# Decoder layer on eight cores: one projection, the first cross scores, one small copy and the first key picks are placed otherwise

**Profile.** The page is one execution under the profiler, slowest core; times in us unless marked ns, Lnnn a source line. Parts: engine busy times, 40 slices in busy tenths (PEclk is TensorE's granted clock), DMA queues, the critical chain, the costliest instruction groups (busy, mean ns, idle before and its releaser), DMA issues.

```text
span 204.9 us, 3449 instructions; the slowest of 8 cores (201.6 to 204.9 us)
## 1 busy us (share of the span) xinstructions
PE 183.6 (90%) x1226; PEld 111.8 (55%) x1226; DVE 124.5 (61%) x236; ACT 116.9 (57%) x253; POOL 58.3 (28%) x108
## 2 busy tenths in 40 slices
PE   7999986796989769989998999898899879999994
PEld 2535654454647445555445555434444456799993
DVE  3796499999999998456489871113890244121212
ACT  3678899999667401155566667622707623544450
POOL 6492648994727852218100000000000000000000
PEclk9999999999999999997599999999999999999999
DMA  4862992000000001331200000000000000000000
GB/s 104 179 140 66 387 310 66 0 0 0 0 3 0 0 0 39 50 31 25 51 1 1 4 0 4 0 0 0 3 2 6 0 0 0 3 0 0 2 3 26
DMA packets 5290, 7.72 MB, mean 38 GB/s; under 512 B 2239, under 2 KB 4889, under 8 KB 4889
## 3 DMA queue, kind: packets, MB, share of 16 engines
q1 hardware_dynamic: 4865, 7.30, 14.1%
q10 hardware_dynamic: 408, 0.20, 0.6%
HBM read 6.36 MB, written 0.13 MB: 32 GB/s over the span
## 4 chain that ended last, share of the span: by engine, by line
PE 49%; DVE 18%; issue 7%; ACT 3%; POOL 1%; DVEq 0%; POOLq 0%; ACTq 0%
PE ps L1684 7%; PE ps L1677 7%; PE ps L1203 5%; DVE negm L1096 4%; PE ps L1326 4%; DVE hs L970 4%; PE ps L1526 3%; PE ps L1484 2%; DVE wy L990 2%; PE ps L1534 2%; PE ps L1514 2%; PE ps L1471 1%; DVE negm L1141 1%; PE ps L1540 1%; PE ps L1451 1%
## 5 line engine op out<-in xcount | busy, mean ns | idle before, releaser
L970 DVE TENSOR_TENSOR_SCAN hs<-dA,ps 128x1024 f32<-128x1024 f32 x16 | 36.4, 2278 | 2.9 <-PE ps L1293 2.9
L1203 PE MATMUL ps<-busy 128*128 128x512 bf16 x123 | 35.2, 406 | 1.2 <-DVE dA L917 1.2
L735 ACT ACTIVATE dA<-dts,a_neg 128x255 f32<-128x255 f32 x64 | 27.2, 498 | 4.8 <-DVE hs L970 4.3
L1096 DVE TENSOR_REDUCE negm<-ps 128x1 f32<-128x384 f32 (+1 forms) x32 | 18.7, 620 | 5.9 <-PE ps L1485 5.7
L899 ACT ACTIVATE wy<-ps,cols 128x256 f32<-128x256 f32 x32 | 13.1, 469 | 13.0 <-PE ps L1684 11.3
L1326 PE MATMUL ps<-wy,ident 128*128 128x512 f32 x42 | 20.2, 593 | 0.0
L990 DVE TENSOR_TENSOR wy<-hs,ps 128x1024 f32<-128x1024 f32 x16 | 19.2, 1206 | 0.0
L1203 PEld LDWEIGHTS ps<-busy 128*128 128x128 bf16 x123 | 12.1, 103 | 12.9 <-issue 3.9
L537 POOL TENSOR_TENSOR hs<-uT,bt 128x512 f32<-128x512 f32 x16 | 16.5, 1041 | 5.6 <-DVE uT L1061 5.0
L857 ACT ACTIVATE hs<-ps 128x896 f32<-128x896 f32 x16 | 14.6, 915 | 5.6 <-PE ps L1514 5.5
L1293 PE MATMUL ps<-ident,hs 128*128 128x128 f32 x128 | 16.9, 273 | 0.5 <-POOL hs L537 0.5
(11 more groups left out here) (250 smaller groups left out, 303.8 us busy)
## 6 DMA issues: line engine op xcount, KB each, us to landing
w<-in_w SPq DMA_DIRECT2D x2, 2048.0 KB
mats<-in_mats SPq DMA_DIRECT2D x1, 1028.0 KB, 8.7
k_stack<-parts_k SPq DMA_DIRECT2D x6, 64.0 KB
k_stack<-parts_k SPq DMA_DIRECT2D x9, 38.5 KB
x_tok<-in_x SPq DMA_DIRECT2D x2, 128.0 KB, 2.7
w_in<-in_w_in SPq DMA_DIRECT2D x2, 128.0 KB, 3.3
rows<-in_rows SPq DMA_DIRECT2D x1, 196.0 KB, 9.0
k_stack<-parts_k ACTq DMA_DIRECT2D x3, 64.0 KB
```

Source lines behind the costliest of these rows:

```text
L735: last = nc.scalar.activation(dA[:, order.index((c, p)) % DA_RING, d, n, 1:CH], dts[:, c, d, 1:CH], ACT.Exp, scale=a_neg[:, d, 2 * p + n:2 ...
L970: scanned.by(nc.vector.tensor_tensor_scan(states, dA[:, k % DA_RING, :, :, :].rearrange("p d n t -> p (d n t)"), driven, 0.0, ALU.mult, AL ...
L1096: s_max.by(nc.vector.tensor_reduce(negm[:, h // GH, i, h % GH:h % GH + 1], ps[:, n % MAX_RING, 0:CH + P * (i + 1)].unsqueeze(1), AX.X, ALU ...
L1203: mm(ps[:, bank, :], busy[:, 0:P], busy[:, :], start=True, stop=True)
```

**Timings so far.**

- time, median of 3 (lowest to highest): 205.58 us (205.52 to 206.17)
- the profiled execution's own time; its slowest core's span: 207.08 us; 204.9 us (core 3)
- spans of the other cores: five between 201.6 and 201.9 us, core 4 among them; core 7 203.4 us
- mean granted TensorE clock: 0.983 on core 3, 0.992 on core 7, 1.000 on the six others
- busy share on core 3: TensorE 90%, VectorE 61%, ScalarE 57%, GpSimd 28%

**Task.**

```python
def _mha(xq, xk, xv, Wq, bq, Wk, bk, Wv, bv, Wo, bo, causal):
    q = jnp.einsum('bsd,hde->bhse', xq, Wq) + bq[None, :, None, :]
    k = jnp.einsum('bsd,hde->bhse', xk, Wk) + bk[None, :, None, :]
    v = jnp.einsum('bsd,hde->bhse', xv, Wv) + bv[None, :, None, :]
    scores = jnp.einsum('bhqe,bhke->bhqk', q, k) * scale
    ...
    w = jax.nn.softmax(scores, axis=-1)
    out = jnp.einsum('bhqk,bhke->bhqe', w, v)
    out = out.transpose(0, 2, 1, 3).reshape(out.shape[0], out.shape[2], D)
    return out @ Wo + bo
...
h = _mha(x, x, x, Wq1, bq1, Wk1, bk1, Wv1, bv1, Wo1, bo1, causal=True)
out = _mha(h, encoder_k, encoder_v, Wq2, bq2, Wk2, bk2, Wv2, bv2, Wo2, bo2, causal=False)
```

**Modification.** Five edits. The projection of head group 2 in self-attention comes behind the last products with v and no longer between them. In cross-attention the scores of group 0 are issued ahead of turning the second half's maxima, with five fillers ahead of them where nine stood. The turned second half is copied out of PSUM by VectorE and not by ScalarE, with a semaphore of its own. `pick_k`, by which the first keys are picked, has 128 rows where it had 32, those beyond 32 zero, and the matmuls read all 128 rows of the key parts. The memset that clears `pick_k` and `pick_r` covers 128 partitions.

```diff
-        pick_k = late_bf[0:32, 0:GH * PICK_W].rearrange("p (m c) -> p m c", m=GH)
+        pick_k = late_bf[:, 0:GH * PICK_W].rearrange("p (m c) -> p m c", m=GH)
...
             for a in range(2):
-                sp.wait_ge(nm2_sb.sem, nm2_sb.at(a))
+                if a:
+                    sp.wait_ge(nm2_late.sem, nm2_late.at(1))
+                else:
+                    sp.wait_ge(nm2_sb.sem, nm2_sb.at(0))
                 sp.dma_start(q2_stack[NM_ROW:KEXP, a * H // 2:(a + 1) * H // 2, :], nmT2[:, a, :]).then_inc(nm2_in[a], 16)
...
-                pick_k_sb.by(pool.memset(late_bf[0:96, 0:GH * (PICK_W + 96)].bitcast(FP32), 0.0), "zero")
+                pick_k_sb.by(pool.memset(late_bf[:, 0:GH * (PICK_W + 96)].bitcast(FP32), 0.0), "zero")
...
-            for a in range(2):
-                act.wait_ge(nm2_ps.sem, nm2_ps.at(a))
-                nm2_sb.by(nc.scalar.copy(nmT2[:, a, :], ps[0:PARTS * H // 2, 6 + a, 0:NQ]), a)
+            act.wait_ge(nm2_ps.sem, nm2_ps.at(0))
+            nm2_sb.by(nc.scalar.copy(nmT2[:, 0, :], ps[0:PARTS * H // 2, 6, 0:NQ]), 0)
...
+            dve.wait_ge(nm2_ps.sem, nm2_ps.at(1))
+            nm2_late.by(nc.vector.tensor_copy(nmT2[:, 1, :], ps[0:PARTS * H // 2, 7, 0:NQ]), 1)
             f_x2.by(nc.vector.tensor_tensor(x2[:, :, :], x1[:, T - CT:T, :], row("bo2").unsqueeze(1).to_broadcast([P, CT, D]), ALU.add), "bias")
...
                             last = mm(ps[0:96, bank, chunk(n)], pick_k[:, h, at:at + 96],
-                                      parts[s][0:32, j, :], start=(j == 0), stop=(j == PARTS - 1))
+                                      parts[s][:, j, :], start=(j == 0), stop=(j == PARTS - 1))
...
-                    if step == 2:
+                    if step == (3 if g == G - 2 else 2):
                         project_h(g)
...
                     half = 0 if (a, k) == (1, 6) else 1
                     if half:
-                        keep_busy(9, 7)
+                        keep_busy(5, 7)
+                        cross_scores(0)
                     pe.wait_ge(nm2_split.sem, nm2_split.at((half, "p2")))
...
-                pe.wait_ge(nm2_sb.sem, nm2_sb.at(1))
+                pe.wait_ge(nm2_late.sem, nm2_late.at(1))
...
-            cross_scores(0)
             cross_scores(1)
```

More of the change, by code:

```diff
@@ L355, in decoder_kernel @@
         nm2_ps = sig("nm2_ps", range(2))
-        nm2_sb = sig("nm2_sb", range(2))
+        nm2_sb = sig("nm2_sb", range(1))
+        nm2_late = sig("nm2_late", [1])
         csc_ps = sig("csc_ps", range(G))
@@ L508, in picks_k @@
                 settle()
-                pick_k_sb.by(pool.memset(late_bf[0:96, 0:GH * (PICK_W + 96)].bitcast(FP32), 0.0), "zero")
+                pick_k_sb.by(pool.memset(late_bf[:, 0:GH * (PICK_W + 96)].bitcast(FP32), 0.0), "zero")
                 pool.wait_ge(pick_k_sb.sem, pick_k_sb.at("zero"))
                 of_head = lambda j: ident[32 * j:32 * j + 32, 32 * j:32 * j + 32].rearrange("p (m e) -> p m e", e=HD)
-                pick_k_sb.by(pool.tensor_copy(pick_k[:, :, (PARTS - 1) * HD:PICK_W].rearrange("p m (j c) -> p m j c", c=32)[:, :, :, 0:HD],
+                pick_k_sb.by(pool.tensor_copy(pick_k[0:32, :, (PARTS - 1) * HD:PICK_W].rearrange("p m (j c) -> p m j c", c=32)[:, :, :, 0:HD],
                                               of_head(0).unsqueeze(2).to_broadcast([32, GH, PARTS, HD])), "ones")
@@ L1579, in _, with cross_scores @@
             proj_ps.by(mm(ps[:, 0, 0:NQ], mat("wq2"), hT[:, :], start=True, stop=True), "q2")
+            def cross_scores(g):
+                pe.wait_ge(nm2_in[g // 2], 16)
+                if g >= 2:
+                    pe.wait_ge(cprobs.sem, cprobs.at(g - 2))
+                if g == 1:
+                    pe.wait_ge(c_max.sem, c_max.at(CROSS_UNITS[-1]))
+                at = (3 if g % 2 == 0 else 0) * BANK
+                for c in range(GH):
+                    mm(psf[:, at + c * NQ:at + (c + 1) * NQ], k2_stack[0:KEXP, GH * g + c, 0:P], q2_stack[0:KEXP, GH * g + c, :], start=True, stop=True)
+                for c in range(GH):
+                    last = mm(psf[32 * c:32 * c + 32, at + GH * NQ:at + CROSS], k2_stack[0:KEXP, GH * g + c, P:SKP], q2_stack[0:KEXP, GH * g + c, :],
+                              start=True, stop=True)
+                csc_ps.by(last, g)
             pe.wait_ge(v2_sb.sem, v2_sb.at(f"v2b{GH - 1}"))
```

**Predicted.** TensorE's order was taken to set the end in both attentions, and its clock on two cores at the start of self-attention: 205.58 - 0.45 - 0.9 - 1.35 gives 202.9 us, between 202.1 and 204.7.

**Effect.** The edit saved 1.2% of the run time.

The time fell from 205.62 us (median of 6, 205.32 to 207.2) to 203.33 us (median of 6, 202.51 to 204.23); the ratio is 0.9879, 95% interval 0.9837 to 0.9922. The profiled execution took 203.23 us with a slowest span of 201.4 us, on core 2.

A forecast was written before the change was run, and what follows sets the result against it.

The forecast's parts named there:

- The projection: End of self-attention: group 2's projection put behind the last products with v lets group 3's sums start 0.45 us sooner.
- The cross scores: Start of cross-attention: with four fillers fewer, the first exponential starts about 1.05 us sooner; 0.9 us taken as gain.
- The clock: Start of self-attention, behind the first key picks: full-height picks keep TensorE's clock on the dipped cores, 1.35 us.
- likelier-than-not guess: First key picks of self-attention: at full height the remaining cores also hold the clock, chance 0.6; with the dip left, 204.2 us.
- a constant 2.2 us: Outside the slowest core's span: the profiled execution's 207.08 us are 2.2 over its span, used to match the median.
- first maxima that land too late: Cross-attention: moved scores find their first maxima not yet landed, ending about 207 us; chance of slower overall 0.08.
- a clock that falls near 152 us among fewer fillers: Cross-attention: thinner fillers let the clock fall as at 94, costing 3 us, about 207; chance of slower overall 0.08.

**Why the prediction was right, and which of its steps was not.**

Forecast were 202.9 us, between 202.1 and 204.7; measured were 203.33 us and, in a second timing, 202.84. The main cause of the gain is the order of TensorE's work: on a core that kept its clock, the stretch from the turning of the tokens ahead of self-attention to the last expert's addition fell from 112.11 to 110.61 us. The two moves, each made alone, took 0.76 and 0.80 us off it; the picks on 128 rows alone left it at 112.06 to 112.11.

- **The projection, forecast at 0.45 us: right mechanism, too small.** The last products with v went into TensorE's wait for the normalised group 2, and the sums of group 3 began 0.47 us sooner, as forecast. What the forecast left out is that the sums had waited for an eviction, begun when the filler ahead of them had ended, and taken 0.71 us from there; now they begin while a filler still runs, and end 0.45 us behind it. Alone, this move gave 0.76 us.
- **The cross scores, forecast at 0.9 us: right mechanism, slightly too large.** The first scores of cross-attention came 1.08 us sooner, beyond what the projection's move had brought, as forecast (1.05), the first products with v 0.95 and group 2's scores 0.83, since these wait for the second maxima's transfer, which is issued scarcely sooner (some 0.1 us by the same count) and takes 2.11 us. Alone, the move gave 0.80 us. The Trainium skill, page "DMA: Bandwidth & Descriptors", section "Anatomy of one DMA — SWDGE (gpsimd) path", gives a transfer a fixed part of about 2.0 us whatever its size, there for transfers issued by GpSimd; this one was issued by SyncE and moves 12.0 KB, and its 2.11 us agree.
- **The copy of the second maxima by VectorE, not priced apart in the forecast, brings nothing inside the spans.** With this copy put back on ScalarE the same stretch took 110.54 to 110.57 us, with VectorE 110.59 to 110.65. ScalarE's first exponential comes 0.5 us later then, but the products behind it waited for fillers anyhow and came 0.12 us later, and group 2's scores waited for the transfer anyhow and came no later.
- **The clock, forecast at 1.35 us: right in kind, twice too large.** The likelier-than-not guess that picks on 128 rows keep the clock was borne out. The picks are the matmuls that bring the first keys into their stack. In traces of four kernels with 32-row picks the granted clock fell between 94 and 103 us on 8 of 32 cores (the dip), in four traces with 128 rows on none of 32. The picks themselves took 1.48 us either way. The fall is to half speed: 0.50 was granted from 97 to 100 us on the two cores where it lasted longest; there it cost some 2.9 us, on the other six 1.5. The Trainium skill, page "TensorE: Matmul & The Clock Gate", section "What's actually happening", has two levels, 1.2 and 2.4 GHz; the 0.50 agrees. With 128 rows alone the kernel took 204.85 us for 205.52, 0.67 us less. The forecast had the slowest core some 1.5 us behind the others and put 1.35 into the sum without a working for the difference. The step that failed is that, without the dip, the slowest core ends with the others. In the timed executions the slowest core was on average 1.21 us behind the median core before, and still 0.62 us with 128 rows alone: cores that keep the clock reach self-attention up to 0.9 us apart, some lose the clock between 15 and 25 us, and some wait 3 to 4 us and not 2.2 for their last store.
- **What no step foresaw.** The time outside the slowest span, which the forecast took as a constant 2.2 us, was 2.18 us before and 1.84 in the whole change (medians of 33 and 12 executions). With the picks alone it is 2.17 (12 executions) and with the projection alone 2.22 (one); with the cross scores and their copy moved alone it is 1.90 (one), and with all but the picks 1.88 (12). So some 0.3 us of the gain came with that edit and lie outside every core's instructions; what makes them is not shown. In the one execution with the copy by ScalarE it was 2.11, which points to the copy; but 4 of the 12 executions with the picks on 32 rows had 2.07 to 2.15 with the copy by VectorE, so that stays open.

The averages add up: 205.51 us before and 203.25 after, over 33 and 12 executions, are 2.26 us apart. The median core gave 1.56 us of it, the time outside the spans 0.32, and the slowest core's distance from the median 0.38 (1.21 to 0.83 us). That the total came so near the forecast is in part luck: the clock's term, 1.35 us in the sum, was too large by 0.7 to 1 us, and the moves, worth 0.15 us more than the sum had, and the 0.3 us that it did not have made up half to two thirds of that.

That it would end slower, by first maxima that land too late or by a clock that falls near 152 us among fewer fillers, didn't come about: the scores ran straight behind the fillers, and no core lost its clock after 103 us in any trace. But the first was near: the transfer of the first maxima released the scores' weight load only 0.05 us before the scores began.

**What to carry to other kernels.**

Put work that waits for nothing into the wait of what stands behind it, and count two things: the start that is freed, and whether the next operation then starts while the engine is still busy, and not after it has run dry. When a chain is pulled forward, look for the transfer that is not pulled with it: its landing time caps the gain, and slack ahead of it makes nearby shifts free. With a time set by the slowest of eight cores, removing one cause of lateness is worth its distance to the next cause, not to the median core.

**What the runs showed of the hardware that I had not expected.**

- Twelve matmuls with the same columns and the same 1.48 us let the clock fall behind them on 8 of 32 cores when they used 32 rows, and on none of 32 when they used 128, the added rows of the picks being zero. How late a core got there doesn't separate them: the eight turned their tokens at 87.41 to 87.86 us after their start, and so did 17 of the 32 cores with 128 rows. The runs show that the rows matter here, not why.
- The same two matmuls (128x256, float32) took 0.70 us when they began after the end of the bf16 filler ahead, and 0.59 us when they began 0.17 us before its end, 0.45 us of it behind that end in the chain.
- The wait for the last store, 2.2 to 2.3 us on nearly all cores, was 3.2, 3.6 and 3.8 us on three of 64, with the same work.
